# Value products of a whole sequence in one group, and a longer ring of transposed probabilities

## The chip, the cores and the metric

The kernel runs on one core of one Trainium2 chip. Times are device microseconds of one execution, as the median of several runs; the profile is one further execution, taken by the hardware profiler. The engines are TensorE (PE in the profile, with its weight loads as PEld), VectorE (DVE), ScalarE (ACT), GpSimd (POOL) and SyncE (SP), which only issues transfers here.

## The reference, cut to what matters

The kernel computes one decoder layer for eight sequences of 128 tokens with 128 features: self-attention with learned relative positions, cross-attention with a causal mask, and a mixture of 64 experts, each followed by a residual and a layer norm. The part that the change touches is the last line but one of both attentions, the product of probabilities and values, for 16 heads of 8 features:

```python
logits = jnp.einsum('bhqd,bhkd->bhqk', q, k) * scale
probs = jax.nn.softmax(logits + pos, axis=-1)
out = jnp.einsum('bhqk,bhkd->bhqd', probs, v)
out = jnp.transpose(out, (0, 2, 1, 3)).reshape(b, n, d)
return out @ proj_w.T + proj_b
...
x = _layernorm(x + _L0_attn_ref(x, ...), axis=-1)
x = _layernorm(x + _L0_xattn_ref(x, ctx_1024, ctx_1024, ...), axis=-1)
x = _layernorm(x + _L0_ffn_ref(x, ...), axis=-1)
```

## The kernel before, in words

After a preparation (weights turned, keys, queries, values and all relative-position biases made), one loop over steps s drives every engine. Each engine has its own copy of the loop, written by hand, with semaphores between them; nothing reorders it, so an engine that waits holds back all that is written behind.

**Units and steps.** A unit U is four heads of one sequence; four units (NG) make a sequence, 32 units an attention stage, and 64 units (STAGES) both. Sequences are numbered B = 0 to 7 in self-attention and 8 to 15 in cross-attention. At step s TensorE makes the scores of unit s (`scores`, lines 727 to 747: four transposes of the bias, L740, or in cross-attention the mask, L743, then L746); VectorE takes their negated row maxima (`maxima`, L1215); ScalarE takes the exponentials (`exps`, L979). At step s TensorE also transposes the probabilities of unit s-2 (`transpose_probs`, L758), and VectorE or ScalarE copies them out of PSUM into the ring `probs_t` (`probs_out`, L1222 or L988). `values_of` (lines 762 to 771) multiplies them with the values, four matmuls of 9 columns each, at four column positions of the array, all into PSUM bank 5; each becomes two instructions in the trace. `pv_done` counts the units that it has finished.

**A sequence's later steps.** Counted from the sequence's first step 4B, with the table of offsets on line 60: at 6 ScalarE copies the outputs of all four units out of bank 5 (`outputs_out`, L994), which waits for `pv_done`; at 8 TensorE turns them back (`back`, L785) and VectorE normalises (`normalise`, L1230 and L1231, tile `o_norm`); at 9 they are turned again (L793); at 10 comes the output projection (L798) and the residual with its statistics on VectorE (L1241 to L1243); at 11 ScalarE makes the deviation (L1006, L1012); at 12 VectorE writes the layer norm into `x_tok` (`layer_norm`, L1248); at 13 TensorE turns those tokens (`turn_tokens`, L805), and at 14 it uses them for the cross-attention queries (L812) or the router (L815). So four sequences overlap in steps, and the step 4B+12 of sequence B is the step 4(B+1)+8 of the next.

**Cross-attention's transfers.** SyncE stores the cross-attention queries of sequence b in DRAM (L442) and gathers the stacked queries and keys of a later sequence (L452, L456). Its queue is in order too, and holds the loads of the expert weights (L465, L469); from the third on, these wait for GpSimd's splitting of an earlier piece (L616, L618), which begins after the last scores of self-attention (L609 to L613).

**The expert stage** starts at step 65 (MOE0): `expert_up` and `expert_down` (L723), `spread_root` (L857), which comes behind `values_of` in TensorE's loop, L1346 on VectorE, L1070 and L1071 on ScalarE, L634 on GpSimd.

In TensorE's loop the order within a step is: scores, expert products up, back, turn, tokens, transposes of probabilities, projection, use of tokens, values. Before the change the values go in pairs: those of units s-4 and s-3 at each even step.

Of the kernel before, what the change touches and what calls it, by code (L numbers as in the profile page):

```python
# [15 lines left out]
F32R = mybir.dt.float32r  # L16
# [4 lines left out]
NB, L, D = 8, 128, 128  # L21
H, HD = 16, 8
NG, GH = 4, 4
# [19 lines left out]
STAGES = 2 * NU  # L43


LT = 2
LV = LT + 1
MOE0 = STAGES + 1
CH = NPAIR + NSH
ROOTS, ROOT_RING = 2, 5  # L50
# [2 lines left out]
LD = 4  # L53
STEPS = MOE0 + 2 * CH + LD
R = LD + 1
# [34 lines left out]
BS, BX, BP, BO, BM, BN = (1, 4, 0), 2, (3, 7), 5, 6, 7  # L90
# [70 lines left out]
def decoder_layer(nc, x, ctx_in, qkv_w, qkv_b, proj_w, proj_b, rel_emb, wq, wk, wv, wo,  # L161
                  router_w, corr, up_w, down_w, sh_up, sh_down, out):
    with ExitStack() as ctx:
        def sb(name, shape, dt=F32):
            return ctx.enter_context(nc.sbuf_tensor(name, shape, dt))

        def sem(name):
            return ctx.enter_context(nc.semaphore(name))

        ps = [ctx.enter_context(nc.psum_tensor(f"bank{n}", [128, 512], F32)) for n in range(8)]  # L170
# [23 lines left out]
        with ExitStack() as second:  # L194
            def sb2(name, shape, dt=F32):
                return second.enter_context(nc.sbuf_tensor(name, shape, dt))


            incoming = sb2("incoming", [128, 2, 2 * E * IM // NB])
            probs = sb2("probs", [128, 3, 512])  # L200
            probs_t = sb2("probs_t", [128, 3, 512])
            k_bd2 = sb2("k_bd2", [128, NG, GH, L], F32R)
            q_stk2 = sb2("q_stk2", [128, NG, L], F32R)
            x1_t = sb2("x1_t", [128, 2, L])
            behind = sb2("behind", [128, 256])
            k_bd0 = sb2("k_bd0", [128, NG, GH, L], F32R)
            k_bd1 = sb2("k_bd1", [128, NG, GH, L], F32R)
            q_stk0 = sb2("q_stk0", [128, NG, L], F32R)
            q_stk1 = sb2("q_stk1", [128, NG, L], F32R)

        roots = sb("roots", [128, ROOT_RING, ROOTS, HT])
        scaled = sb("scaled", [128, 3, HT])
        unit = sb("unit", [128, 3, HT])
        unit_hi = sb("unit_hi", [128, R, HT], F32R)
        unit_lo = sb("unit_lo", [128, R, HT], F32R)


        ident = sb("ident", [128, 128])
# [112 lines left out]
        pv_done = sem("pv_done")  # L331
# [25 lines left out]
        pt_out_v = sem("pt_out_v")  # L357
# [15 lines left out]
        pt_out_a = sem("pt_out_a")  # L373
# [265 lines left out]
        def _(pe):  # L639
# [61 lines left out]
            for n in range(L // 4):  # L701
# [3 lines left out]
                for m in range(4):  # L705
# [3 lines left out]
                                            start=True, stop=True)  # L709
# [52 lines left out]
            def values_of(U):  # L762
                B, g = U // NG, U % NG
                wait_probs(U)
                if g == 0 and B >= 1:
                    pe.wait_ge(ot_out, B)
                for h4 in range(GH):
                    last = nc.tensor.matmul(ps[BO][32 * h4:32 * h4 + NV, g * L:(g + 1) * L],  # L768
                                            v_aug[:, B // NB, B % NB, head_of(g, h4), :],
                                            probs_t[:, U % 3, h4 * L:(h4 + 1) * L], start=True, stop=True)  # L770
                last.then_inc(pv_done, 1)

            def read_tokens(B):
# [111 lines left out]
            for s in range(STEPS):  # L885
                k = s - MOE0
                if s < STAGES:
                    scores(s)
                if 0 <= k < 2 * CH:
                    expert_up(k)  # L890
                if at_step(s, BACK) is not None:
                    back(at_step(s, BACK))
                if at_step(s, TURN) is not None:
                    turn_outputs(at_step(s, TURN))
                if at_step(s, TOKENS) is not None:
                    turn_tokens(at_step(s, TOKENS))
                if 0 <= s - LT < STAGES:
                    transpose_probs(s - LT)
                if at_step(s, PROJ) is not None:
                    output_projection(at_step(s, PROJ))  # L900
                if at_step(s, USE) is not None:
                    use_tokens(at_step(s, USE))
                if 0 <= s - LV < STAGES and (s - LV) % 2 == 1:
                    values_of(s - LV - 1)
                    values_of(s - LV)
                if s in CT:
                    turn_weights(CT.index(s))
                if 0 <= k + 1 - NSH < EARLY:
                    spread_root(k + 1 - NSH)
                if k == CH + LD + 2:  # L910
                    turn_y(0)
                if LD <= k:
                    expert_down(k - LD)
# [4 lines left out]
        def _(act):  # L918
# [64 lines left out]

            def probs_out(U):
                act.wait_ge(probst_ready, U + 1)
                if U >= 3:
                    act.wait_ge(pv_done, U - 2)
                nc.scalar.copy(probs_t[:, U % 3, :], ps[BP[U % 2]][:, :]).then_inc(pt_out_a, 1)  # L988

            def outputs_out(B):  # L990
                act.wait_ge(pv_done, NG * (B + 1))
# [92 lines left out]
            for s in range(STEPS):  # L1084
                k = s - MOE0
                if at_step(s, TURN) is not None:
# [32 lines left out]
        def _(dve):  # L1119
# [97 lines left out]

            def probs_out(U):
                dve.wait_ge(probst_ready, U + 1)
                if U >= 3:  # L1220
                    dve.wait_ge(pv_done, U - 2)
                nc.vector.tensor_copy(probs_t[:, U % 3, :], ps[BP[U % 2]][:, :]).then_inc(pt_out_v, 1)  # L1222

            def normalise(B):

# [199 lines left out]
```

## Time and profile before

| | |
|---|---|
| median of 3 runs | 282.61 us (281.99 to 283.95) |
| the profiled execution | 283.57 us, of which 281.8 us are the span of the trace |
| TensorE busy | 254.9 us (90%) |
| ScalarE, VectorE busy | 215.0 us (76%), 202.9 us (72%) |
| GpSimd busy | 140.9 us (50%) |
| value products L768 | 512 instructions, 55.1 to 170.1 us, in 32 groups of 16 |

The busy shares are means over stages that are limited by different things. In the trace self-attention lies between 50 and 101 us, cross-attention between 101 and 170 us, the expert stage from 162 us to the end. A row's "idle before" names the work whose end released the instruction. Weight loads (PEld) are drawn as an engine of their own and run ahead of the matmuls. Neighbouring matmuls overlap in the trace by their modelled length, so the time that a group takes on TensorE is read from its start to the start of the next group.

### The profile page before, as it was taken

The numbers are of one execution on the slowest core, as the hardware profiler recorded it, in microseconds if no ns is written. First come the engines' busy times: TensorE is split into PE (matmuls) and PEld (weight loads), VectorE is DVE, ScalarE is ACT, GpSimd is POOL, SyncE is SP. The second block draws the span as 40 slices with busy tenths as digits, with TensorE's granted clock in tenths as the row PEclk, the third lists the DMA queues.
The fourth block names the chain that finished last, engine by engine and source line by source line (L and its number), as shares of the span: only waits on it lengthen the run. The fifth ranks groups of instructions, "written<-read, shape, count | busy, mean of one in ns | idle before, by whom it ended". The sixth has DMA issues, their size and how long they took to land.

```text
span 281.8 us, 5973 instructions
## 1 busy us (share of the span) xinstructions
PE 254.9 (90%) x1912; PEld 202.6 (72%) x1912; DVE 202.9 (72%) x564; ACT 215.0 (76%) x569; POOL 140.9 (50%) x135
## 2 busy tenths in 40 slices
PE   4989999999999999989895769999998999999980
PEld 3579998788888877767663444768786888788850
DVE  2598736778888889978999964588994547755514
ACT  7462660889999999989997766788887897698850
POOL 5009001500111159656364004388998998699970
PEclk9999999999999999999999988999999999999996
DMA  6709320497633316756560002976571895597101
GB/s 125 175 9 398 125 76 0 114 238 263 182 88 97 87 46 141 170 161 179 168 179 1 1 2 86 229 183 187 169 200 31 214 235 172 149 223 196 47 0 37
DMA packets 52243, 37.94 MB, mean 135 GB/s; under 512 B 15794, under 2 KB 43124, under 8 KB 52212
## 3 DMA queue, kind: packets, MB, share of 16 engines
q1 hardware_dynamic: 52212, 37.57, 49.7%
q8 instruction: 15, 0.25, 0.4%
q14 instruction: 16, 0.13, 0.1%
HBM read 30.48 MB, written 7.08 MB: 133 GB/s over the span
## 4 chain that ended last, share of the span: by engine, by line
PE 55%; DVE 12%; POOL 10%; SPq 7%; issue 6%; DMA 5%; ACT 3%; POOLq 1%; DVEq 0%; ACTq 0%
PE bank L723 19%; PE bank L707 10%; POOL unit_lo L634 8%; PE bank L740 5%; PE bank L758 5%; SPq L456 4%; PE bank L768 3%; PE bank L746 3%; DMA qc_dram<-q_lo 2%; PE bank L656 2%; DVE neg_max L1215 2%; SPq L452 2%; PE bank L663 1%; PE bank L785 1%; DMA x_tok<-in_x 1%
## 5 line engine op out<-in xcount | busy, mean ns | idle before, releaser
L634 POOL TENSOR_TENSOR unit_lo<-unit,unit_hi 128x512 fp32r<-128x512 f32 x68 | 86.8, 1299 | 33.5 <-ACT unit_hi L1071 32.2
L979 ACT ACTIVATE probs<-bank,neg_max 128x128 f32<-128x128 f32 x224 | 64.8, 408 | 4.7 <-DVE neg_max L1215 4.5
L1346 DVE SCALAR_TENSOR_TENSOR scaled<-bank,roots 128x512 f32<-128x512 f32 x64 | 43.8, 687 | 28.4 <-PE bank L723 22.4
L1070 ACT ACTIVATE unit<-scaled 128x512 f32<-128x512 f32 x68 | 42.9, 630 | 18.1 <-DVE scaled L1346 17.3
L1215 DVE TENSOR_REDUCE neg_max<-bank 128x4 f32<-128x512 f32 x56 | 38.4, 687 | 11.3 <-PE bank L746 10.7
L1071 ACT ACTIVATE unit_hi<-scaled 128x512 fp32r<-128x512 f32 x68 | 41.9, 617 | 0.0
L758 PE MATMUL bank<-ident,probs 128*128 128x128 f32 x256 | 38.9, 274 | 2.9 <-ACT probs L979 2.9
L758 PEld LDWEIGHTS bank<-ident,probs 128*128 128x128 f32 x256 | 30.2, 140 | 8.0 <-ACT probs L979 5.2
L746 PE MATMUL bank<-k_bd,q_stk 128*128 128x512 f32 x64 | 34.0, 532 | 0.0
L707 PE MATMUL bank<-spread,rel_t 128*128 128x128 f32 x256 | 28.9, 275 | 0.0
L707 PEld LDWEIGHTS bank<-spread,rel_t 128*128 128x128 f32 x256 | 28.7, 192 | 0.1
L723 PE MATMUL bank<-unit_hi,w_hi 128*128 128x512 f32 x64 | 25.7, 402 | 1.1 <-POOL unit_lo L634 1.0
L723 PE MATMUL bank<-x_hi,w_hi 128*128 128x512 f32 x64 | 25.3, 395 | 0.0
L723 PE MATMUL bank<-unit_lo,w_hi 128*128 128x512 f32 x64 | 25.0, 390 | 0.0
L723 PE MATMUL bank<-x_lo,w_hi 128*128 128x512 f32 x64 | 24.9, 390 | 0.0
L723 PE MATMUL bank<-unit_hi,w_lo 128*128 128x512 f32 x64 | 24.9, 390 | 0.0
L723 PE MATMUL bank<-x_hi,w_lo 128*128 128x512 f32 x64 | 24.9, 389 | 0.0
L1222 DVE COPY probs_t<-bank 128x512 f32<-128x512 f32 x32 | 21.8, 681 | 0.6 <-PE bank L758 0.6
L988 ACT COPY probs_t<-bank 128x512 f32<-128x512 f32 x32 | 20.4, 638 | 2.4 <-PE bank L758 2.4
L600 POOL CAST q_hi<-q_t 128x128 fp32r<-128x128 f32 x8 | 2.4, 296 | 36.9 <-ACT q_t L1032 36.9
L768 PE MATMUL bank<-probs_t,v_aug 128*9 128x128 f32 x512 | 20.6, 278 | 0.0
L1170 DVE TENSOR_SCALAR spread<-q_t,head_mask 128x256 f32<-128x256 f32 x64 | 18.2, 364 | 3.1 <-PE bank L707 2.1
(202 smaller groups left out, 478.9 us busy)
## 6 DMA issues: line engine op xcount, KB each, us to landing
roots<-root_dram SPq DMA_DIRECT2D x60, 256.0 KB, 4.5
q_stk<-q_dram SPq DMA_DIRECT2D x16, 128.0 KB, 3.2
k_bd<-k_dram SPq DMA_DIRECT2D x32, 64.0 KB, 2.3
incoming<-in_L_ffn_up_w SPq DMA_DIRECT2D x4, 512.0 KB, 4.5
q_stk<-qc_dram SPq DMA_DIRECT2D x16, 128.0 KB, 3.1
k_bd<-kc_dram SPq DMA_DIRECT2D x32, 64.0 KB, 2.6
incoming<-in_L_ffn_down_w SPq DMA_DIRECT2D x4, 512.0 KB, 4.2
k_dram<-k_hi SPq DMA_DIRECT2D x2, 512.0 KB, 3.5
```

The lines of the kernel that those rows point to most:

```text
L634: nc.gpsimd.tensor_tensor(unit_lo[:, k % R], unit[:, k % 3], unit_hi[:, k % R], ALU.subtract).then_inc(lo_ready, 1)
L707: last = nc.tensor.matmul(bank_of(f"bias{n}")[:, m * 128:(m + 1) * 128], rel_t[:, L - 1 - i:2 * L - 1 - i], q_spread[:, i // 32 % 2, i % 3 ...
L723: ins = nc.tensor.matmul(bank, w[a], act[b], start=(first and n == 0), stop=(last and n == 2), skip_group_check=True)
L746: nc.tensor.matmul(bank[:, :], q_stk[r][:, g, :], k_bd[r][:, g].rearrange("p h j -> p (h j)"), start=False, stop=True, skip_group_check=Tr ...
L758: last = nc.tensor.transpose(ps[BP[U % 2]][:, h4 * L:(h4 + 1) * L], probs[:, U % 3, h4 * L:(h4 + 1) * L], ident[:, :])
L768: last = nc.tensor.matmul(ps[BO][32 * h4:32 * h4 + NV, g * L:(g + 1) * L], v_aug[:, B // NB, B % NB, head_of(g, h4), :], probs_t[:, U % 3, ...
L979: last = nc.scalar.activation(probs[:, U % 3, h4 * L:(h4 + 1) * L], ps[BS[U % 3]][:, h4 * L:(h4 + 1) * L], ACT.Exp, bias=neg_max[:, U % 4, ...
L1070: nc.scalar.activation(unit[:, k % 3], scaled[:, k % 3], ACT.Square)
L1071: nc.scalar.activation(unit_hi[:, k % R], scaled[:, k % 3], ACT.Square).then_inc(hi_ready, 1)
L1215: nc.vector.tensor_reduce(neg_max[:, U % 4, :], s4, AX.X, ALU.max, negate=True)\
L1222: nc.vector.tensor_copy(probs_t[:, U % 3, :], ps[BP[U % 2]][:, :]).then_inc(pt_out_v, 1)
L1346: ins = nc.vector.scalar_tensor_tensor(scaled[:, k % 3], h, 0.0, roots[:, n % ROOT_RING, c % ROOTS], ALU.max, ALU.mult)
```

## The change

The four units' value products are issued together at step 4B+6, behind the other work of that step, where before two stood at step 4B+4 and two at step 4B+6. The ring `probs_t` grows from three units to five, so that a unit's copy may wait longer for its product; the tiles beside it in SBUF are placed in another order, and the waits for a free slot count five units back instead of three.

```diff
+PT_RING = NG + 1
...
+            probs_t = sb2("probs_t", [128, PT_RING, 512])
             probs = sb2("probs", [128, 3, 512])
-            probs_t = sb2("probs_t", [128, 3, 512])
...
-            behind = sb2("behind", [128, 256])
...
+        above = sb("above", [128, 768])
...
-                                            probs_t[:, U % 3, h4 * L:(h4 + 1) * L], start=True, stop=True)
+                                            probs_t[:, U % PT_RING, h4 * L:(h4 + 1) * L], start=True, stop=True)
...
-                if 0 <= s - LV < STAGES and (s - LV) % 2 == 1:
-                    values_of(s - LV - 1)
-                    values_of(s - LV)
+                if 0 <= s - LV < STAGES and (s - LV) % NG == NG - 1:
+                    for n in range(NG):
+                        values_of(s - LV - NG + 1 + n)
...
-                if U >= 3:
-                    act.wait_ge(pv_done, U - 2)
-                nc.scalar.copy(probs_t[:, U % 3, :], ps[BP[U % 2]][:, :]).then_inc(pt_out_a, 1)
+                if U >= PT_RING:
+                    act.wait_ge(pv_done, U - PT_RING + 1)
+                nc.scalar.copy(probs_t[:, U % PT_RING, :], ps[BP[U % 2]][:, :]).then_inc(pt_out_a, 1)
```

VectorE's copy changes in the same way. Line numbers behind line 47 are one higher in the changed kernel. Only TensorE's order differs; on the other engines the same instructions stand in the same order.

TensorE, self-attention, steps 16 to 18 before (`x8` are the eight matmuls of two units; `x_tok` is the layer norm's result, `o_t` the outputs copied by ScalarE):

```order
L768 MATMUL bank5<-probs_t,v_aug 9x128 x8
L740 MATMUL bank4<-ident,pos 128x128 x4
L746 MATMUL bank4<-k_bd0,q_stk0 128x512
L793 MATMUL bank2<-ident,o_norm 128x128
L805 MATMUL bank6<-ident,x_tok 128x128
L758 MATMUL bank7<-ident,probs 128x128 x4
L740 MATMUL bank0<-ident,pos 128x128 x4
L746 MATMUL bank0<-k_bd0,q_stk0 128x512
L758 MATMUL bank3<-ident,probs 128x128 x4
L798 MATMUL bank2<-w_t,on_t 128x128
L812 MATMUL bank6<-x1_t,wc_t 128x128
L768 MATMUL bank5<-probs_t,v_aug 9x128 x8
```

and the same place in the changed kernel:

```order
L759 MATMUL bank3<-ident,probs 128x128 x4
L741 MATMUL bank4<-ident,pos 128x128 x4
L747 MATMUL bank4<-k_bd0,q_stk0 128x512
L794 MATMUL bank2<-ident,o_norm 128x128
L806 MATMUL bank6<-ident,x_tok 128x128
L759 MATMUL bank7<-ident,probs 128x128 x4
L741 MATMUL bank0<-ident,pos 128x128 x4
L747 MATMUL bank0<-k_bd0,q_stk0 128x512
L759 MATMUL bank3<-ident,probs 128x128 x4
L799 MATMUL bank2<-w_t,on_t 128x128
L813 MATMUL bank6<-x1_t,wc_t 128x128
L769 MATMUL bank5<-probs_t,v_aug 9x128 x16
```

The pair ahead of the scores of step 17 is gone, and its eight matmuls stand at the end of step 18, before the next scores.

TensorE at step 66, the last value products, before:

```order
L798 MATMUL bank2<-wc_t,on_t 128x128
L815 MATMUL bank6<-rw_t,x_t 128x64
L768 MATMUL bank5<-probs_t,v_aug 9x128 x8
L857 MATMUL bank3<-q_lo,pick 128x512
```

and in the changed kernel:

```order
L799 MATMUL bank2<-wc_t,on_t 128x128
L816 MATMUL bank6<-rw_t,x_t 128x64
L769 MATMUL bank5<-probs_t,v_aug 9x128 x16
L858 MATMUL bank3<-q_lo,pick 128x512
```

Twice as many value products stand ahead of the first `spread_root` (`pick`), and none at step 64.

## Rows read from the trace of the kernel before

**Rows 1.** Busy time by stretch: start and end, length, then each engine's busy us.

```profile
50.00:101.40 51.40, 50.72 (x558) 42.52 (x557) 42.20 (x89) 45.81 (x163) 6.42 (x10) 1.00 0.56 152
136.00:167.00 31.00, 23.12 (x233) 16.03 (x233) 28.82 (x126) 25.98 (x95) 8.67 (x8) 1.00 0.26 73
```

**Rows 2.** Timeline, TensorE, one sequence of self-attention: start, length, instruction.

```profile
72.19 0.66 PE L740 MATMUL bank<-ident,pos 128*128 128x128 f32 x4
...
72.93 0.60 PE L758 MATMUL bank<-ident,probs 128*128 128x128 f32 x4
73.36 0.60 PE L740 MATMUL bank<-ident,pos 128*128 128x128 f32 x4
73.72 0.48 PE L746 MATMUL bank<-k_bd,q_stk 128*128 128x512 f32 x1
...
74.47 0.60 PE L758 MATMUL bank<-ident,probs 128*128 128x128 f32 x4
75.00 0.63 PE L768 MATMUL bank<-probs_t,v_aug 128*9 128x128 f32 x16
75.55 0.66 PE L740 MATMUL bank<-ident,pos 128*128 128x128 f32 x4
75.97 0.48 PE L746 MATMUL bank<-k_bd,q_stk 128*128 128x512 f32 x1
...
76.41 0.33 PE L805 MATMUL bank<-ident,x_tok 128*128 128x128 f32 x1
...
79.22 0.66 PE L740 MATMUL bank<-ident,pos 128*128 128x128 f32 x4
```

**Rows 3.** Timeline, weight loads, the same place; in brackets idle time before.

```profile
75.00 0.34 PEld L768 LDWEIGHTS bank<-probs_t,v_aug 128*9 128x9 f32 x16 [0.17 <-issue]
...
76.41 0.14 PEld L805 LDWEIGHTS bank<-ident,x_tok 128*128 128x128 f32 x1 [0.19 <-DVE x_tok L1248]
```

**Rows 4.** Timeline, VectorE, the same place.

```profile
73.13 0.69 DVE L1215 TENSOR_REDUCE neg_max<-bank 128x4 f32<-128x512 f32 x1 [0.23 <-PE bank L746]
73.73 0.68 DVE L1222 COPY probs_t<-bank 128x512 f32<-128x512 f32 x1
...
75.21 0.29 DVE L1231 TENSOR_TENSOR o_norm<-bank,rden 128x128 f32<-128x128 f32 x1
75.42 0.68 DVE L1222 COPY probs_t<-bank 128x512 f32<-128x512 f32 x1
76.02 0.34 DVE L1248 TENSOR_SCALAR x_tok<-res,moments,rstd 128x128 f32<-128x128 f32 x1
```

**Rows 5.** Timeline, ScalarE, the same place.

```profile
72.33 0.59 ACT L994 COPY o_t<-bank 128x512 f32<-128x512 f32 x1 [0.32 <-PE bank L768]
...
76.59 0.27 ACT L1000 COPY on_t<-bank 128x128 f32<-128x128 f32 x1
```

**Rows 6.** Line L805 over the whole trace: durations, first and last start.

```profile
L805 PE MATMUL bank<-ident,x_tok x16: 271/329/332, 69.4 to 184.4; 128*128 128x128 f32 x16
```

**Rows 7.** The chain of waits, cross-attention: start, length, what it is.

```profile
101.42 0.62 POOL sh_hi L611
...
106.85 0.39 SPq L465
...
119.72 3.06 DMA qc_dram<-q_lo
...
132.60 3.15 DMA k_bd<-kc_dram
...
137.36 0.56 PE bank L768 x16
...
138.51 0.69 DVE neg_max L1215
```

**Rows 8.** Timeline, VectorE, at that place.

```profile
138.51 0.69 DVE L1215 TENSOR_REDUCE neg_max<-bank 128x4 f32<-128x512 f32 x1 [0.35 <-PE bank L746]
```

**Rows 9.** The chain of waits, step 66.

```profile
169.58 0.97 PE bank L768 x16
170.55 1.07 PE bank L857 x2
```

**Rows 10.** As rows 1, step 66; behind POOL's busy time stands TensorE's clock.

```profile
169.00:170.00 1.00, 1.00 (x16) 0.78 (x18) 0.64 (x3) 0.39 (x2) 0.86 (x1) 0.50 0.00 0
170.00:171.00 1.00, 1.00 (x13) 0.38 (x6) 0.71 (x2) 0.68 (x2) 0.00 (x0) 0.72 0.00 0
```

More of the change, by code:

```diff
@@ L199, in decoder_layer @@
             incoming = sb2("incoming", [128, 2, 2 * E * IM // NB])
+            probs_t = sb2("probs_t", [128, PT_RING, 512])
             probs = sb2("probs", [128, 3, 512])
-            probs_t = sb2("probs_t", [128, 3, 512])
             k_bd2 = sb2("k_bd2", [128, NG, GH, L], F32R)
-            q_stk2 = sb2("q_stk2", [128, NG, L], F32R)
-            x1_t = sb2("x1_t", [128, 2, L])
-            behind = sb2("behind", [128, 256])
             k_bd0 = sb2("k_bd0", [128, NG, GH, L], F32R)
@@ L209, in decoder_layer @@
             q_stk1 = sb2("q_stk1", [128, NG, L], F32R)
+            q_stk2 = sb2("q_stk2", [128, NG, L], F32R)
+            x1_t = sb2("x1_t", [128, 2, L])
         roots = sb("roots", [128, ROOT_RING, ROOTS, HT])
@@ L1219, in probs_out @@
                 dve.wait_ge(probst_ready, U + 1)
-                if U >= 3:
-                    dve.wait_ge(pv_done, U - 2)
-                nc.vector.tensor_copy(probs_t[:, U % 3, :], ps[BP[U % 2]][:, :]).then_inc(pt_out_v, 1)
+                if U >= PT_RING:
+                    dve.wait_ge(pv_done, U - PT_RING + 1)
+                nc.vector.tensor_copy(probs_t[:, U % PT_RING, :], ps[BP[U % 2]][:, :]).then_inc(pt_out_v, 1)
             def normalise(B):
```

## The prediction

> **What bounds the kernel now.** I first read busy time by stretch, since the shares of the whole span mix stages. In self-attention TensorE is busy 50.72 of 51.40 us, ScalarE 45.81, VectorE 42.20; at the end of cross-attention VectorE leads with 28.82 of 31.00 us and TensorE has 23.12 [rows 1]. So in the first stage the reader looks for what TensorE does, and would expect that anything saved there shortens the kernel.
>
> The timeline of TensorE over one sequence of self-attention prices the moved work. Without a value group, L758 to L740 to L746 takes 73.72 - 72.93 = 0.79 us; with a pair between, 75.97 - 74.47 = 1.50 us [rows 2]. A pair therefore costs 0.71 us. What of that is its sixteen instructions and what is the change of kind, the weight loads show: all sixteen are loaded within 0.34 us, behind an idle 0.17 us [rows 3], and the group takes 0.55 us from its start to the next L740 [rows 2]. A 128-column transpose costs 0.44/4 = 0.11 us, by L758 to L740 (0.43 us for four) [rows 2]; the values run four column positions at once, and four rounds of 0.107 us (a quarter of 0.43) make 0.43 us for sixteen, an estimate. So the work of a pair is 0.43 us and its two borders 0.28 us.
>
> The second thing to see is what TensorE waits for between two value groups. Call V the start of the first L740 behind the group at step 4B+6 (72.19 here). At V+4.22 = 76.41 TensorE turns the tokens (L805), whose weight load stood idle 0.19 us for VectorE's layer norm [rows 2, 3]. VectorE writes that norm at 76.02, done at 76.36 [rows 4]: TensorE starts 0.05 us later, so the two are level. And VectorE's way there begins at V too: at 73.13 it had stood idle 0.23 us for the scores behind V [rows 4], and from there its seven instructions follow each other without a gap up to the norm at 76.36. That is V+0.94 to V+4.17, the same 3.23 us whatever TensorE does with its own time. The layer norm is an equal bound of the half period from V to L805, though TensorE looks like the only one.
>
> **The change, part by part.**
>
> *The pair at step 4B+8 goes* (75.00 in the rows). It stood between V and L805. TensorE could be at L805 0.71 us earlier, but the norm still lands at V+4.17. It waits instead: gain about zero, 0.05 us at most. The o_norm that L793 needs, just ahead of it, is done at 75.21 + 0.29 = 75.50 = V+3.31, and asks for less than that.
>
> *Its eight matmuls come to step 4B+10's end*, the second half of the period, from L805 to the next V: 79.22 - 76.41 = 2.81 us [rows 2]. No border is added, sixteen instructions are: +0.43 us. Bounds: 0.34 us (the time in which sixteen weight loads went) [rows 3] and 0.56 us (the full length of the group with its way out) [rows 7]. I take the middle, since it leaves out the border and keeps the columns. So a period goes from 7.03 to 7.46 us. TensorE's borders are indeed halved, 0.28 us a sequence, but what is saved lands in front of a wait.
>
> Does ScalarE hold up? It waits 0.32 us for the outputs at V+0.14 and is back at L1000 at V+4.40 [rows 5], its own work between being 4.26 us. It waits from the same V as now, and everything from L805 on keeps its distance, so the longer wait in front of V is time that ScalarE has: it sits idle 0.75 instead of 0.32 us. The transposes of step 4B+9 need exponentials that are ready by then as now.
>
> *How many periods?* L805 occurs first at 69.4 us [rows 6], in the third period. The first two sequences have no norm to wait for, and there the saving counts: 2 x 0.28 = -0.56 us. Five periods (behind the groups of sequences 1 to 5) grow: 5 x 0.43 = +2.15 us. Sum up to the last scores of self-attention: **+1.6 us** (+1.14 to +2.24 with the bounds).
>
> *Does this reach the end?* The chain of waits leaves TensorE right there: GpSimd's splitting starts after the last self-attention scores (101.42), SyncE's load is released by it (106.85), and behind it in SyncE's queue the gathers and the stored queries follow each other to the keys that arrive by 135.75 [rows 7]. That queue starts 1.6 us later and its own steps do not change, so TensorE and its longer value groups in between run inside it: +1.6 us at 136 us, as long as TensorE's own lateness stays within its waits for those keys.
>
> *At 137.36 a pair is itself on the chain*, and VectorE waits 0.35 us for the scores behind it [rows 7, 8]. The pair is gone from this step: **-0.35 us**. From there VectorE is the bound (28.82 of 31.00 us, rows above), and value groups are off the chain.
>
> *At step 66 the last value group is on the chain*, 169.58 to 170.55, ahead of `spread_root` [rows 9]. It runs 0.97 us since the granted clock is 0.50 there and 0.72 on the mean of the next microsecond [rows 10]: at 1.2 GHz the same sixteen take nearly twice their 0.56 us. Sixteen more cost 0.43 us if the clock comes back when it did, 0.86 us if it stays low: **+0.5 us**. In the expert stage nothing is changed, and I let the difference through.
>
> *The longer ring and the other order of tiles*: no engine gains or loses an instruction. A copy of unit U now asks for the product of U-5. With a group at each 4B+6, the copy of unit 4B+5 at step 4B+7 asks for unit 4B, just finished. No copy waits; with the old three slots they would have.
>
> Sum: 1.6 - 0.35 + 0.5 = +1.75 us. The profiled execution took 283.57 us (span 281.8), so it would be 285.3; it is 0.96 us above the median of the three runs, 282.61, on which I place the forecast: **284.4 us**, 0.6% slower.
>
> **The rivals.**
>
> *A: TensorE's borders are saved.* By its busy time TensorE is the bound in self-attention [rows 1], and sixteen of 32 groups lose a border: 16 x 0.28 = 4.5 us, so 278.1 us. Against it stands the norm that lands level with L805 in every period. It decides if VectorE's way from V were shorter, by 0.71 us or so. I give it 12%. The Trainium skill (TensorEngine Tiling (Array Packing), Key Properties) says that changing the tiling mode drains TensorE. The idle 0.17 us ahead of the group and the 0.28 us of its borders agree with that [rows 3]; what the rule alone would promise is this rival's time.
>
> *B: ScalarE's wait travels on.* In cross-attention too, outputs come out of PSUM behind the group, 0.43 us later in each of eight sequences, in front of the exponentials of the same step. If ScalarE and not the queue of transfers sets the pace there, up to 8 x 0.43 = 3.4 us come on top of my sum: 282.61 + 1.75 + 3.4 = 287.8 us. For it: ScalarE is nearly as busy as TensorE was in self-attention. Against: the chain names SyncE from 107 to 132 us, and VectorE behind it [rows 7]. It decides once the waits for keys are gone. 16%.
>
> *C: the loss does not arrive.* TensorE has room in cross-attention, as its 23.12 of 31.00 us say; if the queue of transfers had been about to be held by something that does not move, the +1.6 us would be swallowed, and what is left is -0.35 + 0.5: 282.8 us. The chain is against it, since it starts at the last self-attention scores. 13%.
>
> *The clock* belongs to none of these. Around 169 us it is low [rows 10]. If such a stretch comes twice, or not at all, the time moves by one to two microseconds. It widens my own case.
>
> **Numbers.** My case has 59%, with its own range 283.2 to 285.9 us (norm periods at 0.34 or 0.56, the last group at 0.43 or 0.86, the clock). Range for 8 in 10: from 281.3, which takes in C and leaves out A, to 287.0, which leaves out most of B. A measurement here tells about 1% from no change, 2.8 us. Faster by over 1%, under 279.8: most of A, 11%. Slower by over 1%, over 285.4: B and the upper end of my case, 16 + 11 = 27%. Within 1%: 62%.
>
> **What would show it.** In the changed profile: a group of 32 value instructions that takes 0.96 to 1.0 us to the next L741; a period of 7.4 to 7.5 us from V to V in self-attention; TensorE idle some 0.6 us ahead of L806, released by VectorE's x_tok; ScalarE's wait for the outputs of 0.7 us and more; the last self-attention scores 1.6 us later; the first SyncE load behind GpSimd's splitting later by as much. Wrong it would be if the period were 6.75 us (A), if ScalarE's exponentials held TensorE in cross-attention (B), or if the two traces were level again at 136 us (C).

## The result, and the profile after

The changed kernel ran at 285.71 us (median of four runs, 284.02 to 286.02) against 282.3 us for the kernel before on the same chip. The ratio is 1.0116, with a 95% interval of 1.0067 to 1.0165: slower by 3.4 us, of which the interval allows 1.9 to 4.7. The same kernel, run again later beside the others, gave 1.0153 (1.0118 to 1.0188). The forecast was 284.4 us in a range of 281.3 to 287.0. The direction and the mechanism of self-attention came out as forecast; the amount is nearly twice the 1.75 us of the sum. Ratios, and the medians by granted clock further down, leave out the few executions that were over 1.5% above the fastest of their kernel.

The two profiled executions lie closer together than the medians: the one of after, 284.02 us, was its fastest run, the one of before, 283.57 us, lies 1.0 us above its kernel's median. So the traces are compared place by place and not by their ends. Places are counted from the first scores of self-attention, since the work ahead of them moves by half a microsecond from run to run. They start at 49.41 us in the trace of before and here in after. The columns of a timeline are start, duration, engine, line, operation and what it writes and reads, and the idle time in front of it.

```profile
48.88 0.38 PE L741 MATMUL bank<-ident,pos 128*128 128x128 f32 x2
```

**Self-attention did what the steps said.** This is TensorE's timeline of one period, the one that answers to [rows 2]:

```profile
71.64 0.66 PE L741 MATMUL bank<-ident,pos 128*128 128x128 f32 x4
...
75.03 0.31 PE L794 MATMUL bank<-ident,o_norm 128*128 128x128 f32 x1
75.86 0.33 PE L806 MATMUL bank<-ident,x_tok 128*128 128x128 f32 x1 [0.52 <-DVE x_tok L1249]
...
78.11 1.06 PE L769 MATMUL bank<-probs_t,v_aug 128*9 128x128 f32 x32
79.10 0.33 PE L741 MATMUL bank<-ident,pos 128*128 128x128 f32 x1
```

V is 71.64 and the next V 79.10: a period of 7.46 us, where it was 7.03. The group of 32 takes 78.11 to 79.10, 0.99 us. L806 stands at V+4.22, exactly where it stood before, and TensorE is now idle 0.52 us in front of it. That idle time is where most of the 0.71 us of the pair and its borders went that the change removed from this half of the period. VectorE's rows show why it cannot come sooner, and answer to [rows 4]:

```profile
72.57 0.69 DVE L1216 TENSOR_REDUCE neg_max<-bank 128x4 f32<-128x512 f32 x1 [0.67 <-PE bank L747]
...
75.46 0.34 DVE L1249 TENSOR_SCALAR x_tok<-res,moments,rstd 128x128 f32<-128x128 f32 x1
```

VectorE waits 0.67 us (0.23 before) for the scores behind V, starts at V+0.93, and has the norm done at V+4.16 (4.17 before). ScalarE's wait for the outputs has grown too. This is the view of the copy `o_t<-bank` of all sixteen sequences, whose last number but one is the sum of the waits in us and whose last is their count; before it was 3.4 us in 11:

```profile
L995 ACT COPY o_t<-bank x16: 585/586/590, 57.9 to 171.1; 128x512 f32<-128x512 f32 x16
  PE bank L769: 8.6, 13
```

Counted from the first scores, the value group of the second sequence ends 0.45 us earlier than before (15.31 against 15.76 us) and that of the seventh 1.71 us later (52.60 against 50.89): 0.45 us gained and five periods of 0.43 us lost.

**The hand-over to the expert weights is as much later.** These two rows answer to the first two of the chain in [rows 7]:

```profile
102.59 0.61 POOL L612 CAST sh_hi<-shared 128x512 fp32r<-128x512 f32 x1 [8.30 <-PE bank L747]
```

```profile
108.01 0.39 SPq L466 DMA_DIRECT2D incoming<-in_L_ffn_up_w  x1
```

From the first scores they stand at 53.71 and 59.13 us, before at 52.01 and 57.44: +1.70 and +1.69 us.

**From there the path is another one than forecast.** The page's chain puts only 2% on transfers and 1% on SyncE's queue, and its links from 100 to 142 us are TensorE, VectorE and ScalarE:

```profile
PE 52%; POOL 12%; DVE 11%; issue 10%; ACT 9%; DMA 2%; SPq 1%; POOLq 1%; DVEq 0%; ACTq 0%
```

No wait of TensorE for the keys of cross-attention is left in the trace of after; before there were three, 3.0 us in all. A store of the queries that took 3.06 us before [rows 7] was answered by the next gather after 1.71 us (120.69 to 122.40 us in SyncE's queue). The lateness was carried by the engines themselves, and it was not constant. At the ends of value groups it is 2.15 us behind the eighth sequence, 2.56 behind the tenth, 1.68 behind the eleventh and 1.91 behind the thirteenth: a longer period adds to it, and a wait for keys in the kernel before takes from it. At the scores that waited for the keys of 135.75 us it is smaller. Before and after:

```profile
135.88 0.38 PE L743 MATMUL bank<-causal,identb 128*128 128x512 bf16 x1 [1.14 <-DMA k_bd<-kc_dram]
```

```profile
136.06 0.38 PE L744 MATMUL bank<-causal,identb 128*128 128x512 bf16 x1
```

From the first scores they stand at 86.47 and 87.18 us, +0.71; the first scores of cross-attention, five sequences earlier at the same place of the loop, stood at +1.71.

**The last 15 us of cross-attention** hold two waits of nearly 3 us, and a stretch of low clock at the end of each. TensorE's timeline, and the windows (start, end, length, busy time and instructions of PE, PEld, DVE, ACT, POOL, then the granted clock, DMA share, GB/s):

```profile
155.16 0.33 PE L794 MATMUL bank<-ident,o_norm 128*128 128x128 f32 x1 [2.87 <-DVE o_norm L1232]
155.41 0.43 PE L806 MATMUL bank<-ident,x_tok 128*128 128x128 f32 x1
155.64 1.06 PE L759 MATMUL bank<-ident,probs 128*128 128x128 f32 x4
...
166.08 0.47 PE L794 MATMUL bank<-ident,o_norm 128*128 128x128 f32 x1 [2.88 <-DVE o_norm L1232]
166.34 0.46 PE L806 MATMUL bank<-ident,x_tok 128*128 128x128 f32 x1
166.60 1.06 PE L759 MATMUL bank<-ident,probs 128*128 128x128 f32 x4
...
169.97 1.06 PE L769 MATMUL bank<-probs_t,v_aug 128*9 128x128 f32 x32
170.96 1.12 PE L858 MATMUL bank<-q_lo,pick 64*128 64x512 f32 x2
```

```profile
136.00:167.00 31.00, 23.51 (x216) 17.91 (x214) 28.35 (x126) 26.70 (x97) 9.20 (x9) 0.92 0.26 73
167.00:171.00 4.00, 4.00 (x48) 3.07 (x46) 2.15 (x7) 2.81 (x8) 1.27 (x1) 0.73 0.01 4
```

Four transposes take 1.06 us where the period above has 0.60: TensorE runs at its lower level, 1.2 GHz, for two stretches of 3.41 us, from 155.5 and from 165.8 us, which is 106.6 and 116.9 us behind the first scores. In the trace of before the waits in front of the same two transposes were 2.50 and 1.97 us, and one such stretch came, 117.7 us behind them.

### The profile page after: what moved, and what is told of

It is laid out like the page before. It is cut to its first block, busy times and chain, and to the rows that moved or that the text cites. A ratio compares the mean times of both kernels' runs of the same rounds, so it can differ in the third digit from the quotient of the medians.

```text
span 282.2 us, 5971 instructions
## 1 busy us (share of the span) xinstructions
PE 254.5 (90%) x1912; PEld 206.2 (73%) x1912; DVE 200.9 (71%) x564; ACT 214.5 (76%) x569; POOL 140.7 (50%) x135
## 4 chain that ended last, share of the span: by engine, by line
PE 52%; POOL 12%; DVE 11%; issue 10%; ACT 9%; DMA 2%; SPq 1%; POOLq 1%; DVEq 0%; ACTq 0%
PE bank L724 17%; POOL unit_lo L635 12%; PE bank L708 10%; ACT probs L980 6%; PE bank L759 6%; PE bank L769 5%; PE bank L741 2%; DVE neg_max L1216 2%; DMA rel_raw<-in_L_attn_rel_emb 2%; PE bank L747 2%; PE bank L664 1%; PE bank L806 1%; DVE x_tok L1249 1%; PE bank L657 1%; PE bank L799 1%
## 5 line engine op out<-in xcount | busy, mean ns | idle before, releaser
L980 ACT ACTIVATE probs<-bank,neg_max 128x128 f32<-128x128 f32 x224 | 63.9, 394 | 3.0 <-DVE neg_max L1216 2.8
L759 PE MATMUL bank<-ident,probs 128*128 128x128 f32 x256 | 40.7, 283 | 1.7 <-ACT probs L980 1.7
L759 PEld LDWEIGHTS bank<-ident,probs 128*128 128x128 f32 x256 | 30.8, 144 | 7.9 <-ACT probs L980 4.5
L741 PE MATMUL bank<-ident,pos 128*128 128x128 f32 x128 | 19.6, 276 | 0.0
```

What stands on the lines that cost most here:

```text
L741: nc.tensor.matmul(bank[:, h4 * L:(h4 + 1) * L], pos[:, row, :], ident[:, :], start=(h4 == 0), stop=False, is_transpose=True, skip_group_c ...
L759: last = nc.tensor.transpose(ps[BP[U % 2]][:, h4 * L:(h4 + 1) * L], probs[:, U % 3, h4 * L:(h4 + 1) * L], ident[:, :])
L980: last = nc.scalar.activation(probs[:, U % 3, h4 * L:(h4 + 1) * L], ps[BS[U % 3]][:, h4 * L:(h4 + 1) * L], ACT.Exp, bias=neg_max[:, U % 4, ...
```

## The experiments

All ran on one core. Ratios are to the kernel before, measured beside each, with their 95% intervals.

### The ring and the tiles alone

The changed kernel, with values in pairs again:

```diff
-                if 0 <= s - LV < STAGES and (s - LV) % NG == NG - 1:
-                    for n in range(NG):
-                        values_of(s - LV - NG + 1 + n)
+                if 0 <= s - LV < STAGES and (s - LV) % 2 == 1:
+                    values_of(s - LV - 1)
+                    values_of(s - LV)
```

> The ring of five units and the new order of tiles, with the value products in pairs as before. Theory (the loss comes from where the value products stand): a period of self-attention of 7.03 us as before, ratio to before 1.000, within 0.003. Rival (the ring or the place of the tiles in SBUF costs something, for example slower copies into probs_t): the copies take longer than 0.68 us on VectorE, or the ratio is 1.005 to 1.012.

Measured: 1.004 (1.0004 to 1.0075), 282.79 us. In the trace nothing of self-attention moves; two value pairs one period apart stand 7.02 us apart:

```profile
71.52 0.62 PE L769 MATMUL bank<-probs_t,v_aug 128*9 128x128 f32 x16
...
78.54 0.62 PE L769 MATMUL bank<-probs_t,v_aug 128*9 128x128 f32 x16
```

The copies into `probs_t` take 681 ns on VectorE and 626 on ScalarE, 681 and 638 before. The ratio lies just above what was expected, and its interval leaves out 1: the ring and the order of tiles may cost up to 0.7%, at a place that the trace did not show. The period's loss is not theirs.

### The layer norm ahead of VectorE's copy of probabilities

On VectorE the norm stands seventh behind V, behind a copy that nobody waits for. The same move of two lines, once in the changed kernel and once in the kernel before:

```diff
-                if 0 <= s - LT < STAGES and probs_by_vector(s - LT):
-                    probs_out(s - LT)
                 if at_step(s, NORM) is not None:
                     layer_norm(at_step(s, NORM))
+                if 0 <= s - LT < STAGES and probs_by_vector(s - LT):
+                    probs_out(s - LT)
```

With groups of four:

> The changed kernel, with VectorE's layer norm of step 4B+12 written ahead of its copy of transposed probabilities instead of behind it. Theory (the saving of the pair lands in front of the wait for the layer norm): the norm is done about 0.57 us earlier, at V+3.60, L806 starts at V+3.65 instead of V+4.22, and the period falls from 7.46 to about 6.89 us; against the changed kernel 5 x 0.57 = 2.9 us less by the end of self-attention, so a time 2 to 3.5 us below it and a ratio to before of 0.997 to 1.004. Rival (TensorE is held by ScalarE, or the longer group costs by itself): the period stays within 0.1 us of 7.46 us, ratio about 1.01.

With pairs:

> The kernel before, with the same move of the layer norm alone. Theory (before, TensorE's own work and the norm are level at L805): the period stays 7.03 us, down by 0.05 us at most, ratio to before 0.997 to 1.001. Rival (the norm alone was the bound of the kernel before, TensorE had room): the period falls by 0.3 us or more and the ratio is 0.99.

Measured: 1.0003 (0.9979 to 1.0028) with groups, 0.9985 (0.9955 to 1.0015) with pairs. The transposes of the tokens stand one period apart, with groups:

```profile
75.19 0.33 PE L806 MATMUL bank<-ident,x_tok 128*128 128x128 f32 x1
...
82.05 0.33 PE L806 MATMUL bank<-ident,x_tok 128*128 128x128 f32 x1
```

and with pairs:

```profile
76.31 0.27 PE L805 MATMUL bank<-ident,x_tok 128*128 128x128 f32 x1
...
83.26 0.27 PE L805 MATMUL bank<-ident,x_tok 128*128 128x128 f32 x1
```

6.86 us against 7.46, and 6.95 against 7.03. The norm earlier by one copy gives the groups 0.60 us a period and the pairs 0.08. So the norm is what holds the group of four, and hardly what holds the pairs: this is the test of the forecast's central step. In the trace of the groups no idle time is left in front of L806. With the norm out of the way groups are 0.09 us a period shorter than pairs, so only a part of their missing 0.28 us counts, and by the whole kernel (1.0003 against 0.9985) no gain of groups over pairs shows.

### Values unit by unit

The kernel before, with four groups of eight in place of two of sixteen:

```diff
-                if 0 <= s - LV < STAGES and (s - LV) % 2 == 1:
-                    values_of(s - LV - 1)
+                if 0 <= s - LV < STAGES:
                     values_of(s - LV)
```

> The kernel before, with the value products of one unit in every step instead of two in every other: the same instructions in 64 groups of 8. Theory (a group has borders of 0.28 us whatever its length, and its instructions 0.21 us a unit): a unit costs 0.49 us on TensorE, two more borders fall on each period, one in either half, and the period grows from 7.03 to about 7.6 us, with 286 to 288 us in all. Rival (the borders are no price of their own, and a group costs 0.35 us a unit in any grouping): the period stays at 7.03 us and the time at that of before.

Measured: 1.0153 (1.0092 to 1.0214), 287.65 us. The period:

```profile
77.96 0.33 PE L805 MATMUL bank<-ident,x_tok 128*128 128x128 f32 x1
...
85.65 0.33 PE L805 MATMUL bank<-ident,x_tok 128*128 128x128 f32 x1
```

7.69 us. That is two groups a period more and 0.66 us more than with pairs, for the same instructions: entering and leaving a group costs 0.33 us here, 0.28 by the forecast. The Trainium skill (TensorEngine Tiling (Array Packing), Key Properties) has a change of tiling mode drain TensorE, and a price per group, whatever its length, agrees with it. So fewer groups are a gain and more of them a cost; single units pay it, groups of four do not cash it in.

### TensorE's waits in the last sequences filled

Here TensorE does idle work where it would wait: repeated mask products ahead of the scores of three units, the back transposes of one sequence four times, the first expert product three times. None of it is asked for by the reference. With groups of four, with pairs, and with pairs and the norm first:

```diff
+FILL_SCORES = {61: 7, 62: 1, 63: 1}
...
+                    for _ in range(1 + FILL_SCORES.get(U, 0)):
                         nc.tensor.matmul(bank[:, :].rearrange("p (h j) -> p h j", h=GH), identb[:, :],
...
+                for g in [g for _ in range(4 if B == 2 * NB - 2 else 1) for g in range(NG)]:
...
+                for _ in range(3 if k == 0 else 1):
```

> The changed kernel with TensorE's long waits at the end of cross-attention filled with repeats of work that it overwrites: at step 61 the mask matmul of the scores seven times more, at steps 62 and 63 once more, at step 64 the turning back of the outputs three times more, at step 65 the first expert product twice more. In the changed kernel's profile TensorE waits 2.87 us and 2.88 us for o_norm there and the clock is low twice, before it 2.50 and 1.97 us and the clock is low once. Theory (the group's removal from step 64 lengthens the second wait, the clock then falls a second time and half of it lies on the chain at the start of the expert stage): the low stretches vanish between 150 and 172 us, and the time falls by 1 to 2 us against the changed kernel, ratio to before 1.004 to 1.008. Rival (the clock is not what makes the difference between 1.75 us forecast and 3.3 us measured): the ratio stays 1.01 or more, with the mean clock near 0.99.

> The kernel before with the same repeats. Theory: before, a low stretch falls mostly where VectorE is the bound, so filling gains little, 0 to 1 us, ratio 0.997 to 1.000, and the distance from here to the filled changed kernel is the part that is not the clock, 1.6 to 2.2 us. Rival: filling gains the same in both, and the distance between them stays 3.3 us.

> The kernel before with the layer norm ahead of the copy, and the repeats. Theory (the two are independent): the period is 6.95 us as with the norm alone, and the clock stays high: 0.5 to 1.5 us below the kernel before, ratio 0.995 to 0.998. Rival (neither is on the chain): ratio 1.000.

Measured: 1.0057 (1.0027 to 1.0086), 0.998 (0.9952 to 1.0009) and 0.9963 (0.9933 to 0.9994). The timeline of TensorE and the windows of the filled group kernel, at the same places as above:

```profile
155.06 0.33 PE L796 MATMUL bank<-ident,o_norm 128*128 128x128 f32 x1 [1.37 <-DVE o_norm L1236]
...
166.00 0.33 PE L796 MATMUL bank<-ident,o_norm 128*128 128x128 f32 x1 [1.52 <-DVE o_norm L1236]
...
169.17 1.06 PE L771 MATMUL bank<-probs_t,v_aug 128*9 128x128 f32 x32
170.16 0.69 PE L862 MATMUL bank<-q_lo,pick 64*128 64x512 f32 x1
```

```profile
136.00:167.00 31.00, 26.47 (x244) 19.55 (x241) 28.86 (x126) 26.50 (x98) 8.66 (x8) 1.00 0.26 74
167.00:171.00 4.00, 3.49 (x46) 2.52 (x45) 2.39 (x7) 3.42 (x10) 1.27 (x1) 1.00 0.00 0
```

The granted clock is 1.00 in both stretches, 0.92 and 0.73 without the fill. The norm of a sequence arrives at the same time (155.06 and 166.00 against 155.16 and 166.08), so VectorE sets the pace there whatever the clock; what is saved lies behind 166 us, where TensorE takes 4.16 us from L796 to `spread_root` (L862) and 4.88 without the fill.

Groups against pairs, both filled, is 1.0057 - 0.998 = 0.77%, or 2.2 us, between some 1.0 and 3.3 us by the two intervals (an estimate). That is what the change costs with the fill on both sides. It is not the placement alone, since the filled pairs have the old ring and tiles, which may hold a part of it (0.4% by the first experiment). The rest of the change's cost goes with the low clock: by the ratios with and without fill it costs groups 0.6 to 1.0% and pairs 0.2%.

The timings of single executions say the same without any fill. Of the 70 of the kernel before, beside all these experiments, 32 have a mean granted clock of 0.985 or more, and in each of the three sets their median lies 0.75 to 0.96 us below that of the others. All ten of the changed kernel, in its two timings, have 0.983 or less.

Pairs with the norm first and the fill, at 281.7 us, is the fastest version of the study, 0.2 to 1.9 us ahead of the kernel before by its interval, which stays below 1. It overlaps with those of either measure alone, so which of the two it owes this to is open.

### ScalarE's copy of the outputs behind its exponentials

The changed kernel; this is the test of rival B, by which ScalarE's longer wait for the outputs holds the exponentials:

```diff
-                if at_step(s, GATHERED) is not None:
-                    outputs_out(at_step(s, GATHERED))
...
                     exps(s)
+                if at_step(s, GATHERED) is not None:
+                    outputs_out(at_step(s, GATHERED))
```

> The changed kernel, with ScalarE's copy of the outputs (step 4B+6) written behind the exponentials of its step instead of ahead of them. Theory (ScalarE has the time that it waits for the group): the wait of 0.6 to 0.75 us ahead of the copy goes, the period of self-attention stays 7.46 us, and the time changes by less than 1 us. Rival (ScalarE's wait for the group travels on through cross-attention): the period there falls from 6.6 us by 0.3 us or more, and the time by 2 us or more, to the level of before.

Measured: 1.0119 (1.0066 to 1.0171). The wait is gone, from 8.6 us in 13 to this, in the view of the same copy:

```profile
  PE bank L769: 0.3, 1
```

and TensorE still stands idle in front of the tokens by the same amount:

```profile
77.36 0.33 PE L806 MATMUL bank<-ident,x_tok 128*128 128x128 f32 x1 [0.52 <-DVE x_tok L1249]
```

The period is 7.46 us and the ratio that of the change. In cross-attention the value groups stand 6.66, 6.49 and 6.44 us apart where the change has 6.64, 6.64 and 6.59, not 0.3 us less as the rival asks. The move also makes the outputs themselves later, so it does not price ScalarE's wait alone; but of the 3.4 us of rival B nothing came back. Rival B falls.

### The change again

> The changed kernel once more, with more runs than its first timing had (ratio 1.0116, interval 1.0067 to 1.0165), on the same chip as the three runs below. Theory (1.9 us from the places of the products, the rest from low clock): ratio 1.009 to 1.013. Rival (the placement alone, and the first timing was high by chance): ratio 1.005 to 1.008.

Measured: 1.0153 (1.0118 to 1.0188), above what was expected. Its trace holds one low stretch, of 6.83 us, from 114.8 us behind the first scores, where that of the first timing has two of 3.41. The two of the six executions with the lowest mean clock, 0.972, took 286.91 and 287.78 us, the four at 0.982 and 0.983 took 285.25 to 285.79. So the upper end of this kernel's cost goes with the granted clock.

### A group that costs no period at all

If the norm and ScalarE's copy are out of the way, and the values are issued behind the next step's scores, VectorE has its scores before the group instead of behind it. Three edits to the changed kernel, with a sixth slot in the ring (a few tiles of equal size change places for it):

```diff
-PT_RING = NG + 1
+PT_RING = NG + 2
...
                     scores(s)
+                if 0 <= s - 1 - LV < STAGES - 1 and (s - 1 - LV) % NG == NG - 1:
+                    for n in range(NG):
+                        values_of(s - 1 - LV - NG + 1 + n)
...
-                if 0 <= s - LV < STAGES and (s - LV) % NG == NG - 1:
+                if s == LV + STAGES - 1:
```

> The four units' value products written behind the scores of the next step instead of ahead of them, with a ring of six units, ScalarE's copy of the outputs behind its exponentials and VectorE's norm ahead of its copy. Theory (VectorE's way to the norm starts at the scores that stand behind the group, so with the group behind them it starts earlier, and TensorE waits for nothing in self-attention): the period is TensorE's own work, 7.03 - 0.28 = 6.75 us, between 6.75 and 6.85, 1.5 to 2 us less than before by the end of self-attention. In all, with the low clock of the group kernels, ratio 0.993 to 0.999. Rival (ScalarE becomes the bound once TensorE is quicker): the period is 7.0 us or more, with TensorE waiting for exponentials, ratio 1.00 or more.

The same with the fill:

> The same with the repeats at steps 61 to 65. Theory: self-attention as in the run above, the low clock stretches gone from 150 to 172 us, 1 to 1.7 us less, ratio 0.989 to 0.995. Rival (the clock costs nothing there): no difference between the two.

Measured: 1.0126 (1.009 to 1.0162) and 1.0117 (1.0088 to 1.0146). The period is the shortest of all kernels:

```profile
75.96 0.33 PE L807 MATMUL bank<-ident,x_tok 128*128 128x128 f32 x1
...
82.74 0.33 PE L807 MATMUL bank<-ident,x_tok 128*128 128x128 f32 x1
```

6.78 us, and the first cross-attention scores come 1.76 us before those of the kernel before. Yet the kernel is as slow as the change. The gain is given back between 57 and 69 us behind the first scores: the eighth value group ends at 58.09 us, the ninth at 68.05, where the kernel before has the ninth at 64.35. From 110.9 us of that trace, all engines and then TensorE alone, 4 us later:

```profile
110.90 2.35 POOL L620 TENSOR_TENSOR w_lo<-incoming,w_hi 128x1024 fp32r<-128x1024 f32 x1
...
111.13 2.19 DVE L1253 TENSOR_SCALAR x_tok<-res,moments,rstd 128x128 f32<-128x128 f32 x1
...
113.38 0.33 PE L807 MATMUL bank<-ident,x_tok 128*128 128x128 f32 x1 [1.78 <-DVE x_tok L1253]
```

```profile
116.94 1.57 PE L770 MATMUL bank<-probs_t,v_aug 128*9 128x128 f32 x32
118.44 0.66 PE L760 MATMUL bank<-ident,probs 128*128 128x128 f32 x4
```

The norm, 0.34 us elsewhere, takes 2.19 us and ends 0.07 us behind GpSimd's subtraction; one sequence earlier the same pair of lines takes 2.37 and 2.34 us. The two together are 3.9 us over their usual length. They are not all of the loss: the granted clock falls for 3.41 us from 114.63 us, 64.2 us behind the first scores, and the ninth value group takes 1.50 us to the next start where the eight ahead of it take 0.99. The lengthened norms come first. The scores of unit 38, at 63.6 us and so ahead of the low clock, are already 1.2 us later than before, where those of unit 32 were 1.76 us earlier. The low clock comes on top. How the loss divides is read from the trace and not tested by a run.

The fill made hardly a difference here, against what was expected. In its trace it did not keep the clock up: one low stretch stands at 63.1 us behind the first scores, ahead of all repeats, and one from 163.93 us. The second catches the repeats themselves:

```profile
163.38 3.19 PE L789 MATMUL bank<-ident,o_t 128*128 128x128 f32 x16 [2.41 <-ACT o_t L1003]
...
169.38 0.27 PE L797 MATMUL bank<-ident,o_norm 128*128 128x128 f32 x1
```

The long wait of this kernel stands in front of the turned-back outputs (ScalarE's copy was moved), where nothing fills it. The sixteen transposes take 3.0 us at the low clock, and L797 starts 2.2 us behind its `o_norm` (done at 167.19 us), held by the repeated expert products. So here the fill lies on TensorE's way, and what it saves it also costs.

### Groups with the norm first, and the fill

> The changed kernel with the norm ahead of the copy, and the repeats. Theory (the two add up: 3.2 us from the norm, 1.7 us from the clock): about 1.5 us below the kernel before, ratio 0.993 to 0.998. Rival (both act on the same microseconds): ratio 1.000 as with the norm alone.

Measured: 1.0008 (0.9978 to 1.0038), at the upper rim of what was expected by its interval and above it by its value. Both measures had helped alone, 0.0113 and 0.0059 in the ratio, and together give no more than the first alone (1.0003). That fits the rival, by which both act on the same microseconds, but it isn't shown. No low stretch is left in its trace, at a mean granted clock of 0.994; only four of its eleven executions have that clock, with a median of 281.3 us, and the other seven, at 0.984 to 0.989, have 282.5. So the fill does not always keep the clock up here, and that is a second account of the missing gain.

## Why the prediction was right, and where it was not

**The rigid norm: right.** The saving in the first half of the period landed in front of the norm, at V+4.22 as before, and moving the norm alone gave the groups 0.60 us a period back. **The price of the second half: right**, 0.43 us by the period, in the middle of the bounds of 0.34 and 0.56. **The first two sequences: nearly**, -0.45 for -0.56 us. **The sum to the last self-attention scores: right**, +1.70 for +1.6 us.

**"That queue starts 1.6 us later and its own steps do not change": wrong in its second half.** SyncE's load starts 1.69 us later, but the steps did change: a store landed sooner, and the wait for keys that had stood on the chain was gone by 136 us. What the step was to supply, a lateness of 1.6 us there, came by the engines, as 1.68 us and 1.91 us at the value groups of the eleventh and thirteenth sequence and 0.71 us at the scores that waited for the keys there. That the amount fits at the groups is luck: the reason given for it was wrong.

**"The pair is gone from this step: -0.35 us": not borne out.** From the last self-attention scores to the transposes at 154.32 and 165.26 us of before, the lateness goes from 1.70 to 1.37 and 1.35 us; 1.25 had been forecast. But these two traces differ by their clocks as well, and against the pairs of the first experiment, whose transpose stands at 164.73 us, the lateness is 1.78 us: against them nothing was won. The two traces of pairs lie 0.43 us apart at this place, more than the term.

**"At step 66 the last value group is on the chain: +0.5 us": the mis-sized term.** With pairs and the longer ring TensorE reads

```profile
164.73 0.33 PE L794 MATMUL bank<-ident,o_norm 128*128 128x128 f32 x1 [1.97 <-DVE o_norm L1232]
...
167.90 0.62 PE L769 MATMUL bank<-probs_t,v_aug 128*9 128x128 f32 x16
168.79 1.09 PE L858 MATMUL bank<-q_lo,pick 64*128 64x512 f32 x2 [0.27 <-issue]
```

and with the filled group, at full clock, 166.00 and 170.16 in the rows above: 4.06 against 4.16 us from L794 to `spread_root`. The pair is followed by an idle 0.27 us, in which ScalarE ends its copy of the roots (`q_lo`, L1046, 168.13 to 168.70 us). The longer group fills it, so the term is +0.1 us at full clock. The two misses cancel: -0.35 and +0.5 were to make +0.15 us, 0 and +0.1 came, and that the sum of 1.75 us lies near the 2.2 us of the filled kernels owes something to this.

**The clock was left outside of the sum, and there the missing time was.** The forecast let a low stretch widen its own case by "one to two microseconds" and gave it no sign. The change has one. It delays each sequence and takes away the pair that stood in the wait for VectorE, and TensorE's waits grow from 2.50 and 1.97 to 2.87 and 2.88 us. All four traces of unfilled groups (the change twice, and those with the norm or the outputs moved) hold a low stretch at 114 to 120 us behind the first scores, of the three of unfilled pairs one; that the longer waits are the reason is argued from this and from the fill, not shown. From L794 (L793 before) to `spread_root` the low clock costs 0.72 us in the profiled execution of the change and 1.16 in that of the kernel before (4.88 against 4.16, and 5.22 against 4.06), so those two traces alone would hide it. By the filled kernels the change costs 2.2 us, and by its two ratios, 1.0116 and 1.0153, the clock 1.1 to 2.1 us more; the forecast of 1.75 us was for the first alone.

**ScalarE and the ring: right and open.** Nothing was won by taking ScalarE's longer wait away. The ring and tiles were costed at nothing; the period agrees, but the whole kernel gives 0.4% (0.04 to 0.75), a part of the missing time that no run places.

**The rivals.** A had the period at 6.75 us; it measured 7.46. With the norm moved it came most of the way in self-attention, to 6.86 us, but groups were then no faster than pairs. B fell by ScalarE's own test. C, by which the lateness would be swallowed in cross-attention, fell by the 1.37 us left at 154 us, though a part of the lateness was swallowed on the way (0.71 us left at the scores of 136 us). The expectations for the experiments missed where they reached past self-attention: twice for the group behind the scores, once for the norm with the fill, and by a little for the ring and the repeat.

## What to carry to other kernels

Where an engine looks like the only bound, follow the chain from one of its results back to it through the other engines: if it comes back level with the engine's own schedule, savings in front of that point are worth nothing and additions behind it cost in full, so moving equal work from the one side to the other makes a kernel slower. First shorten the rigid way (here two lines, 0.60 us a period), then regroup. And look past the stage: the 1.76 us gained by the end of self-attention with the group behind the scores were gone two sequences later.

## What the runs showed of the hardware

A VectorE instruction can wait for the whole rest of a GpSimd instruction. In each of the fourteen traces `x_tok`'s norm overlaps GpSimd's subtraction `w_lo` at least once, ends 0.07 to 0.09 us behind it, and takes longer than its usual 0.34 us by how early in the subtraction it starts: 0.47 us in the changed kernel, 0.93 in the kernel before, 2.19 and 2.37 with the group behind the scores. The kernel before:

```profile
108.66 2.38 POOL L618 TENSOR_TENSOR w_lo<-incoming,w_hi 128x1024 fp32r<-128x1024 f32 x1
...
110.19 0.93 DVE L1248 TENSOR_SCALAR x_tok<-res,moments,rstd 128x128 f32<-128x128 f32 x1
```

It can meet another instruction. In the trace of groups with the norm first, a product of two tiles in SBUF, 0.29 us elsewhere, is held:

```profile
144.83 2.36 POOL L619 TENSOR_TENSOR w_lo<-incoming,w_hi 128x1024 fp32r<-128x1024 f32 x1
144.98 2.35 DVE L1294 TENSOR_TENSOR masked<-biased,gkeep 128x128 f32<-128x128 f32 x1
```

The Trainium skill (SBUF — State Buffer, the section on SBUF's two separate sides) describes the port pair that the two engines share as an exclusive lock, held for a whole instruction, behind which the other fully blocks; on VectorE's side it concerns instructions in a two-port mode or with two inputs in SBUF. The norm's ends, and that of the product, 0.14 us behind the subtraction, agree. A reduction on VectorE at 109.09 us, inside the same subtraction, takes its usual 0.68 us, so not every instruction is held.

The other surprise is the granted clock. TensorE falls to 1.2 GHz 0.35 us behind a wait of 2.87 us and 0.33 us ahead of the end of one of 2.88 us; in the filled kernel with waits of 1.37 and 1.52 us it does not. With the group behind the scores it falls behind waits of 1.96 and 1.78 us as well, one sequence apart, and the low stretches of 3.41 or 6.83 us come at other places from run to run. With the change they cost little where VectorE sets the pace (the norms are within 0.1 us with and without the fill). Where TensorE does, from L794 to `spread_root`, they cost 0.72 to 1.81 us: the unfilled kernels with a low stretch there take 4.88 to 5.97 us with groups and 5.22 with pairs; without one it is 4.16 us with (filled) groups and 4.06 with pairs.
